# Reordering key-stack, bias-tile and normalisation work in the front phase of a fused transformer-and-experts kernel

## The chip, the cores and the metric

The program runs on all 8 cores of one Trainium2 chip. Cores 0 to 3 make up one die, cores 4 to 7 the other. Every core runs the same instructions on its own slice of rows, and no core waits for another. The metric is device time in microseconds (us) of the slowest core; lower is better.

## The reference, cut to what matters

Four images of 196 patches are embedded (a class token in front makes 197 places) and joined with 512 text tokens, so that each of B = 4 batches has T = 709 tokens of 128 features. Then follow one attention block and one expert block:

```
h = concat([tokens(image), text], axis=1)                 # 4 x 709 x 128
n = layernorm(h)                                          # no gain, no bias
q, k, v = split_heads(n @ w_qkv + b_qkv)                  # 8 heads of 16
att = softmax(q @ k.T * scale + bias[query - key]) @ v    # bias from a table, clipped at 128
x = layernorm(n + att @ w_out + b_out) * g1 + b1
h = h + layernorm(x + mlp(x)) * g2 + b2                   # erf gelu
h = h + top2_of_8_experts(layernorm(h))                   # each expert an LSTM over the 4 batches
```

## The kernel before, in words

Each core owns 90 query rows, but needs the keys and values of all 709 tokens of all four batches. The work is written engine by engine in raw instructions: each engine's program is a list in fixed order, and engines meet only through semaphores. So an instruction that waits holds back everything behind it on its own engine. DMAs are issued from SyncE (SP) and, for the image patches, from ScalarE (ACT); all DMAs of SP go through one queue, q1.

**Front phase** (`front_phase`, L385 to L1099). For each batch b: TensorE (PE) embeds the patches (`embed`), VectorE (DVE) sums tokens and takes statistics (`sum_tokens`), GpSimd (POOL) turns them into scale and shift (`norm_terms`), and the normalised tokens n1 are written by two engines: ACT writes tiles 0 to 3 (`apply`, L571, activations of L577) and DVE tiles 4 to 6 (`apply`, L798, L804). PE transposes them, ACT copies the transposes out (`copy_tokens`, L600), and PE projects keys, queries and values.

Scores are computed in two parts: ACT keeps the keys as a high part (`keep_keys`, L594) and DVE computes the remainder, the low part (`low_keys`, L812). SP then copies both parts, by four DMAs within on-chip memory of 177.5 KB each, into one stacked tile kS (`stack_keys`, L535 to L543): for part high, wait for it, issue two DMAs; for part low the same. POOL spreads the queries over heads (`spread_queries`, L706, L715).

Batches 0 and 1 are done densely ahead of the attention loop (`turn_dense`, `project_dense`, `values_dense`). Batches 2 and 3 are done in six pieces each inside the loop (`project_piece`, L978): piece 0 transposes the first four tiles of batch 2's n1 and waits for both `apply(2)` (L987, L988).

**The loop** (L1071 on PE, L660 on ACT, L884 on DVE) runs over 24 row tiles, n = 0 to 23, six to a batch (RT = 6; 120 rows of head and query each). For tile n: PE computes `scores(n)` (L1005; four matmuls of L1020), DVE adds bias tile n % 6 and takes the maximum (`bias_logits`, L841; L849), ACT takes the exponential (L668), PE transposes the result (`turn`, L1030), ACT and DVE copy it out. `scores(n)` for the first tile of a batch waits until the batch's stack has landed (L1014) and its queries are spread (L1013). `bias_logits(n)` for n < 6 waits until bias tile n has landed (L844).

The order on PE around the change (L1061 to L1083) is: embed all batches, transpose 0, project 0, transpose 1, project 1, values 0, scores(0), values 1, scores(1), piece 0, scores(2), piece 1, and so on. The order on ACT (L636 to L645) is: apply(0), copy_tokens(0), apply(1), keep_dense(0), copy_tokens(1), keep_dense(1), copy_values(0), copy_values(1), apply(2), then the loop. DVE (L852 to L870): sum_tokens(3), low_dense(1), one memset, apply(2), a cast, then the loop. SP (L517 to L562): weights, text, `rows`, six bias tiles of 332.3 KB, stack_keys(0), stack_keys(1), eight closing loads, stack_keys(2), expert biases and output weights, stack_keys(3), and last, once all pieces are projected, the expert weights Wi and Wh (2 MB each) into the memory that held the tokens.

**Expert phase** (`expert_phase`, L1102 on): 32 LSTM units and their outputs. The change doesn't touch it.

Of the kernel before, what the change touches and what calls it, by code (L numbers as in the profile page):

```python
# [48 lines left out]
RT = HEADS * NQ // ROWS  # L49
# [37 lines left out]
def every_partition(ap, n):  # L87
    return bass.AP(tensor=ap.tensor, offset=0, ap=[[0, P], [1, n]])
# [296 lines left out]
def front_phase(nc, d, keep, c, C, ps, loads):  # L385
# [5 lines left out]
    with ExitStack() as ctx:  # L391
# [22 lines left out]
        bias_in = tuple(S[f"bias_in{i}"] for i in range(RT))  # L414
# [55 lines left out]
        def turn_banks(b):  # L470
            return ps[:, 2 * BANK:4 * BANK] if b == 0 else ps[:, 0:2 * BANK]

        def kq_banks(b):
            return ps[:, 4 * BANK:6 * BANK] if b == 0 else ps[:, 2 * BANK:4 * BANK]
# [37 lines left out]
        def load_text(queue, b):  # L512
            queue.dma_start(h0[:, b, 1:PLACES, :], d["text"][b]).then_inc(text_in[b], 16)

        @block.sync
        def _(sp):
            sp.dma_start(w_tok[:, FULL, :], d["tok_W"][:, FULL, :]).then_inc(S["weights_in"], 16)  # L517
            sp.dma_start(patches[:, 0, MIDDLE, :], d["patches"][0][:, MIDDLE, :]).then_inc(patches_in[0], 16)
            sp.dma_start(w_tok[0:LAST_ROWS, PCH - 1, :], d["tok_W"][0:LAST_ROWS, PCH - 1, :]).then_inc(patches_in[0], 16)
            sp.dma_start(pos, d["pos"]).then_inc(S["vectors_early"], 16)  # L520
            sp.dma_start(add, d["add"]).then_inc(S["vectors_early"], 16)
            load_text(sp, 0)
            sp.dma_start(keep["ident"][:], d["ident"]).then_inc(S["ident_in"], 16)
            load_text(sp, 1)
            sp.dma_start(s["w_qkv"][:], d["w_qkv"]).then_inc(S["qkv_in"], 16)
            sp.dma_start(s["w_q"][:], d["w_q"]).then_inc(S["qkv_in"], 16)
            sp.dma_start(keep["cols"][:], d["cols"]).then_inc(S["cols_in"], 16)
            sp.dma_start(s["head_of"][:], d["head_of"]).then_inc(S["heads_in"], 16)
            load_text(sp, 2)
            load_text(sp, 3)  # L530
            sp.dma_start(keep["rows"][:], every_partition(d["rows"], ROWS_N)).then_inc(S["rows_in"], 16)
            for i in range(RT):
                sp.dma_start(s["bias"][:, i, :], d["bias"][:, i, :]).then_inc(bias_in[i], 16)

            def stack_keys(b):  # L535

                if b >= RING:
                    sp.wait_ge(S["s_psum"], RT * (b - RING + 1))
                for part, (src, ready) in enumerate(((s["k_hi"], S["k_hi_ready"]), (s["k_lo"], S["k_lo_ready"]))):
                    sp.wait_ge(ready, b + 1)  # L540
                    for g in range(GROUPS):
                        sp.dma_start(s["kS"][part * GD:(part + 1) * GD, g, b % RING, :].bitcast(F32),
                                     src[g * GD:(g + 1) * GD, b % 2, :].bitcast(F32)).then_inc(stacked[b % 2], 16)  # L543

            stack_keys(0)
            stack_keys(1)
            sp.dma_start(s["head_sum"][:], d["head_sum"]).then_inc(loads["closing"], 16)
            for name in ("b_v", "w_out", "w_mlp1", "w_mlp2", "router_w", "pick", "iota"):
                sp.dma_start(keep[name][:], d[name]).then_inc(loads["closing"], 16)
            stack_keys(2)  # L550
            for name in ("Wo", "b", "bo"):
                sp.dma_start(keep[name][:], d[name]).then_inc(loads["outputs"], 16)
            stack_keys(3)

            sp.wait_ge(S["kept"], B)
            sp.wait_ge(S["piece_psum"], PIECES_N)
            for name in ("Wi", "Wh"):
                sp.dma_start(keep[name][:], d[name]).then_inc(loads["experts"], 16)
            for parity in range(2):
                sp.wait_ge(stacked[parity], STACKS * B // 2)  # L560
            sp.wait_ge(loads["closing"], 16 * 8)
            sp.wait_ge(loads["experts"], 16 * 2)  # L562

        @block.scalar
        def _(act):
# [5 lines left out]
            def apply(b):  # L571

                if b >= 2:
                    act.wait_ge(S["n1_turned"], b - 1)
                act.wait_ge(S["shift_ready"], b + 1)
                for t in range(ACT_TILES):
                    ins = act.activation(n1[:, b % 2, t, :], h0[:, b, t, :], ACT.Identity, bias=s["shift"][:, b % 2, t:t + 1],  # L577
                                         scale=s["rstd"][:, b % 2, t:t + 1])
                ins.then_inc(S["normed_act"], 1)

            def keep_queries(b, bank, first):

                if b >= 2:
                    act.wait_ge(S["q_spread"], b - 1)
                for g in range(GROUPS):
                    ins = act.activation(s["qT_hi"][:, b % 2, g, :], bank[:, first + g * P:first + g * P + NQ], ACT.Identity,
                                         bias=keep["cols"][:, C_BQ + g:C_BQ + g + 1])
                return ins

            def keep_keys(b, bank, x, y):  # L590

                if b >= 2 and x == 0:
                    act.wait_ge(stacked[b % 2], STACKS)
                return act.activation(s["k_hi"][:, b % 2, x:y], bank, ACT.Identity, bias=keep["cols"][:, C_BK:C_BK + 1])  # L594
# [5 lines left out]
            def copy_tokens(b):  # L600

                act.wait_ge(S["n1_turned"], b + 1)
                act.activation(xT[:, b % 2, :], turn_banks(b)[:, 0:PLACES * P], ACT.Copy).then_inc(S["xT_ready"], 1)

            def keep_dense(b):

                act.wait_ge(S["kq_psum"], b + 1)
                keep_keys(b, kq_banks(b)[:, 0:TE], 0, TE).then_inc(S["k_hi_ready"], 1)
                keep_queries(b, kq_banks(b), TPAD).then_inc(S["q_hi_ready"], 1)

            def copy_values(b):

                act.wait_ge(S["v_psum"], b + 1)
                keep_values(b, v_banks, 0, NT).then_inc(S["v_ready"], 1)
# [24 lines left out]
            act.wait_ge(S["cols_in"], 16)  # L639
            keep_dense(0)  # L640
            copy_tokens(1)
            keep_dense(1)
            copy_values(0)
            copy_values(1)
            apply(2)  # L645
            act.wait_ge(S["tokens_psum"], B)

            def copy_turned(n):
# [125 lines left out]
        def _(dve):  # L774
# [6 lines left out]
            def sum_tokens(b):  # L781
                dve.wait_ge(text_in[b], 16)
                dve.wait_ge(S["tokens_psum"], b + 1)
                dve.tensor_tensor(h0[:, b, 0, :], tokens_psum(b, 0), pos[:, 0, :], ALU.add)
                dve.tensor_tensor(h0[0:IMG1, b, 1, :], tokens_psum(b, 1)[0:IMG1, :], pos[0:IMG1, 1, :], ALU.add)
                dve.wait_ge(S["own_text_ready"], b + 1)
                dve.tensor_tensor(h0[0:NQ, b, OWN, :], tokens_psum(b, 2)[0:NQ, :], h0[0:NQ, b, OWN, :], ALU.add
                                  ).then_inc(S["tokens_read"], 1)
                dve.wait_ge(S["tokens_read"], b + 1)
                norm_stats(dve, s, S, b, lambda t: h0[:, b, t, :], P, PLACES, TEXT_TILES)  # L790
# [7 lines left out]
            def apply(b):  # L798
                if b >= 2:
                    dve.wait_ge(S["n1_turned"], b - 1)  # L800
                    dve.wait_ge(S["kept"], b - 1)
                dve.wait_ge(S["rstd_ready"], b + 1)
                for t in range(ACT_TILES, PLACES):
                    ins = dve.tensor_scalar(n1[:, b % 2, t, :], h0[:, b, t, :], s["mom"][:, b % 2, t, 0:1], s["rstd"][:, b % 2, t:t + 1],  # L804
                                            ALU.subtract, ALU.mult)
                ins.then_inc(S["normed"], 1)
# [17 lines left out]
            def low_dense(b):  # L824
                dve.wait_ge(S["k_hi_ready"], b + 1)
                dve.wait_ge(S["q_hi_ready"], b + 1)
                low_queries(b, kq_banks(b), TPAD)
                low_keys(b, kq_banks(b)[:, 0:TE], 0, TE).then_inc(S["k_lo_ready"], 1)
# [32 lines left out]
            dve.wait_ge(S["cols_in"], 16)  # L861
            low_dense(0)
            sum_tokens(3)
            low_dense(1)
            dve.memset(logits_at(LOGIT_BUFS - 1)[:, T:TPAD], 0.0).then_inc(S["padded"], 1)
            apply(2)
            dve.wait_ge(S["padded"], 2)
            dve.wait_ge(S["ident_in"], 16)
            dve.wait_ge(S["rows_in"], 16)
# [735 lines left out]
```

## Time and profile before

| what | value |
|---|---|
| median of 3 runs | 202.65 us (200.95 to 203.87) |
| the profiled execution, device time | 203.31 us |
| span of its slowest core (core 3) | 201.2 us |
| spans of the eight cores | 191.8 to 201.2 us |
| PE / DVE / ACT / POOL busy on core 3 | 85% / 62% / 58% / 38% of the span |
| DMA traffic on core 3 | 16.81 MB, mean 84 GB/s |

A span runs from a core's first instruction to its last; the device time is 2.1 us above the slowest span. Instruction rows give start (us from the core's first instruction), duration (us), engine, line, operation, output<-inputs, count; in brackets stands the idle time of the engine just before it and what ended it. "SPq" and "ACTq" are issues of DMAs; a DMA lands later than it is issued.

### The profile page before, as it was taken

Reading aid. Unit: us, or ns where it says so; the run is one execution under the profiler, and the core shown is the slowest. Engines: PE = TensorE matmul, PEld = TensorE weight load, DVE = VectorE, ACT = ScalarE, POOL = GpSimd, SP = SyncE. Lnnn points to the kernel's source line nnn. Section 1 sums busy time; section 2 is a strip of 40 time slices with the busy share of each in tenths; the row PEclk is TensorE's granted clock in tenths of the full one; section 3 lists DMA queues with packets and bytes.
Section 4 is the critical chain, followed back from the end, with each engine's and each line's share of the span. In section 5 each row is a group of like instructions: output and inputs, shape, how many; then the busy total and the mean of one; then the engine's idle time right before and its main releaser. Section 6 shows DMA issues by size and latency. Waiting matters only on the chain. (4 is left out here: it accounts for less than half of the span.)

```text
span 201.2 us, 4465 instructions; the slowest of 8 cores (191.8 to 201.2 us)
## 1 busy us (share of the span) xinstructions
PE 170.9 (85%) x1521; PEld 148.3 (74%) x1521; DVE 124.1 (62%) x444; ACT 116.0 (58%) x314; POOL 76.4 (38%) x164
## 2 busy tenths in 40 slices
PE   6789496096789989999987769969889999999993
PEld 2689355084678779878875769759679889999992
DVE  4008758113586587888658731786848889965433
ACT  0200564019858657757861687837467778767561
POOL 0013778900351038124113241682632544434322
PEclk9999979759999999999999957999969999999999
DMA  6999999950081058960000000000000000000000
GB/s 168 267 296 281 240 229 203 221 117 0 5 212 44 3 145 244 327 270 3 0 3 0 0 5 0 2 0 3 0 0 0 5 2 11 3 0 9 3 0 20
DMA packets 7272, 16.81 MB, mean 84 GB/s; under 512 B 1746, under 2 KB 3426, under 8 KB 6994
## 3 DMA queue, kind: packets, MB, share of 16 engines
q1 hardware_dynamic: 6290, 14.11, 25.4%
q10 hardware_dynamic: 960, 2.43, 4.2%
q8 instruction: 12, 0.20, 0.4%
q14 instruction: 10, 0.08, 0.1%
HBM read 13.44 MB, written 0.18 MB: 68 GB/s over the span
## 5 line engine op out<-in xcount | busy, mean ns | idle before, releaser
L1226 ACT ACTIVATE e_gate<-ps,k_b 128x181 f32<-128x181 f32 (+3 forms) x120 | 39.1, 379 | 18.1 <-PE ps L1425 16.9
L1425 PE MATMUL ps<-k_n2T,k_Wi 128*128 128x90 f32 (+1 forms) x240 | 43.3, 277 | 0.0
L1425 PEld LDWEIGHTS ps<-k_n2T,k_Wi 128*128 128x128 f32 x240 | 39.6, 201 | 0.2
L1424 PE MATMUL ps<-e_start,k_Wh 128*128 128x181 f32 (+1 forms) x128 | 33.9, 348 | 2.6 <-DVE e_start L1330 2.6
L1285 POOL TENSOR_TENSOR e_ig<-e_gate 128x181 f32<-128x181 f32 (+2 forms) x24 | 11.2, 469 | 34.4 <-ACT e_gate L1226 34.4
L1020 PE MATMUL ps<-f_kS,f_q_hi 128*120 128x512 f32 (+1 forms) x48 | 18.3, 382 | 6.3 <-DMA f_kS<-f_k_lo 6.3
L1424 PEld LDWEIGHTS ps<-e_start,k_Wh 128*128 128x128 f32 x128 | 19.8, 195 | 5.1 <-DVE e_start L1330 3.3
L668 ACT ACTIVATE f_logits<-f_logits,f_top 120x709 f32<-120x709 f32 x18 | 16.0, 889 | 10.7 <-DVE f_top L849 10.7
L849 DVE CUSTOM_DVE_ANT_0 f_logits<-ps,f_bias 120x709 f32<-120x709 f32 x18 | 16.0, 894 | 3.6 <-issue 3.6
L1030 PE MATMUL ps<-k_ident,f_logits 120*128 120x120 f32 x108 | 14.8, 268 | 3.4 <-ACT f_shared L652 1.7
L916 PE MATMUL ps<-f_w_tok,f_shared 128*128 128x128 f32 (+5 forms) x120 | 14.2, 276 | 2.4 <-DMA f_shared<-in_patches 2.0
L916 PEld LDWEIGHTS ps<-f_w_tok,f_shared 128*128 128x128 f32 (+5 forms) x120 | 13.4, 163 | 3.4 <-DMA f_w_tok<-in_tok_W 1.8
L1030 PEld LDWEIGHTS ps<-k_ident,f_logits 120*128 120x128 f32 x108 | 11.6, 140 | 5.8 <-issue 2.4
L1020 PEld LDWEIGHTS ps<-f_kS,f_q_hi 128*120 128x120 f32 x48 | 9.2, 192 | 8.4 <-issue 6.4
L876 DVE COPY f_shared<-ps 128x360 f32<-128x360 f32 x24 | 12.7, 530 | 4.2 <-PE ps L1030 3.8
L1020 PE MATMUL ps<-f_kS,f_q_lo 128*120 128x512 f32 (+1 forms) x48 | 14.9, 344 | 0.0
L577 ACT ACTIVATE k_Wi<-k_Wh,f_shift,f_rstd 128x128 f32<-128x128 f32 x16 | 6.6, 486 | 14.3 <-POOL f_shift L729 14.3
L1442 PE MATMUL ps<-k_Wo,e_hs 128*90 128x128 f32 x64 | 12.3, 285 | 1.1 <-POOL e_hs L1294 1.0
L501 POOL TENSOR_TENSOR f_oT<-f_oT,f_inv 128x90 f32<-128x90 f32 x7 | 2.5, 363 | 27.2 <-DVE f_inv L882 27.1
L1424 PE MATMUL ps<-e_state,k_Wh 128*128 128x90 f32 x64 | 12.1, 271 | 0.0
L652 ACT ACTIVATE f_shared<-ps 128x360 f32<-128x360 f32 x24 | 11.2, 465 | 1.1 <-PE ps L1030 1.0
L796 DVE BATCH_NORM_STATS2 f_stats<-k_Wh 128x6 f32<-128x128 f32 x16 | 3.5, 278 | 13.2 <-DMA k_Wh<-in_text 13.2
(158 smaller groups left out, 370.8 us busy)
## 6 DMA issues: line engine op xcount, KB each, us to landing
k_Wi<-in_Wi SPq DMA_DIRECT2D x1, 2048.0 KB, 9.8
k_Wh<-in_Wh SPq DMA_DIRECT2D x1, 2048.0 KB, 14.9
f_bias<-in_bias SPq DMA_DIRECT2D x6, 332.3 KB, 18.3
f_shared<-in_patches ACTq DMA_DIRECT2D x3, 574.0 KB, 10.3
k_Wh<-in_text SPq DMA_DIRECT2D x4, 384.0 KB, 14.1
f_kS<-f_k_hi SPq DMA_DIRECT2D x8, 177.5 KB, 3.4
f_kS<-f_k_lo SPq DMA_DIRECT2D x8, 177.5 KB, 3.9
k_w_mlp<-in_w_mlp SPq DMA_DIRECT2D x2, 256.0 KB, 4.5
```

The source lines that it names most:

```text
L652: act.activation(probs_at(n, 0), turned_at(0), ACT.Copy).then_inc(S["turned_act"], 1)
L668: act.activation(logits_at(n)[:, 0:T], logits_at(n)[:, 0:T], ACT.Exp, bias=s["top"][:, n:n + 1], scale=-1.0).then_inc(S["exp_done"], 1)
L849: dve.tensor_tensor_reduce(logits_at(n)[:, 0:T], scores_at(n)[:, 0:T], s["bias"][:, n % RT, :], -1.0, HIGHEST, ALU.add, ALU.min, s["top"][ ...
L876: dve.tensor_copy(probs_at(n, 1), turned_at(1)).then_inc(S["turned_dve"], 1)
L916: return pe.matmul(tokens_psum(b, t)[0:m, :], patches[0:rows, b, k, first:first + m], w_tok[0:rows, k, :], start=k == 0, stop=k == PCH - 1)
L1020: ins = pe.matmul(scores_at(n)[:, x:y], q, s["kS"][:, g, b % RING, x:y], start=part == "q_hi", stop=part == "q_lo")
L1030: ins = pe.transpose(turned_at(half)[:, t, :], logits_at(n)[:, k0:k0 + P], keep["ident"][0:ROWS, 0:ROWS])
L1226: act.activation(gate(u, g), gate_psum(u, g), ACT.Tanh if g == GG else ACT.Sigmoid, bias=keep["b"][:, UNITS[u][1], g:g + 1]).then_inc(S["g ...
L1285: pool.tensor_tensor(s["ig"][:, rank(u) % 2, 0:WIDTH[st]], gate(u, IG), gate(u, GG), ALU.mult).then_inc(S["ig_ready"], 1)
L1424: pe.matmul(out, keep["Wh"][:, e, cols], begin(u, H), start=True, stop=False)
L1425: ins = pe.matmul(out[:, 0:x.shape[1]], keep["Wi"][:, e, cols], x, start=st == 0, stop=True)
L1442: ins = pe.matmul(y, s["hs"][:, e, st, :], keep["Wo"][:, e, :], start=False, stop=e == E - 1)
```

## The change

Bias tiles 0 and 1 are still issued ahead of the first key stack; tiles 2 to 5 are issued between the first stack and the second. ACT's apply(2) moves from behind copy_values(1) to between copy_tokens(1) and keep_dense(1). DVE's apply(2) moves from behind low_dense(1) and the memset to between sum_tokens(3) and low_dense(1). No instruction is added or removed.

```diff
@@ -512,6 +512,9 @@
+        def load_bias(queue, i):
+            queue.dma_start(s["bias"][:, i, :], d["bias"][:, i, :]).then_inc(bias_in[i], 16)
+
@@ -529,8 +532,8 @@
             sp.dma_start(keep["rows"][:], every_partition(d["rows"], ROWS_N)).then_inc(S["rows_in"], 16)
-            for i in range(RT):
-                sp.dma_start(s["bias"][:, i, :], d["bias"][:, i, :]).then_inc(bias_in[i], 16)
+            for i in range(2):
+                load_bias(sp, i)
@@ -543,6 +546,8 @@
             stack_keys(0)
+            for i in range(2, RT):
+                load_bias(sp, i)
             stack_keys(1)
@@ -639,10 +644,10 @@
             keep_dense(0)
             copy_tokens(1)
+            apply(2)
             keep_dense(1)
             copy_values(0)
             copy_values(1)
-            apply(2)
             act.wait_ge(S["tokens_psum"], B)
@@ -861,9 +866,9 @@
             low_dense(0)
             sum_tokens(3)
+            apply(2)
             low_dense(1)
             dve.memset(logits_at(LOGIT_BUFS - 1)[:, T:TPAD], 0.0).then_inc(S["padded"], 1)
-            apply(2)
             dve.wait_ge(S["padded"], 2)
```

## Rows read from the trace of the kernel before

**Rows 1.** Spans and mean granted TensorE clock, by core

```profile
core 0: 191.8 us, clock 0.982
core 1: 195.4 us, clock 0.965
...
core 3: 201.2 us, clock 0.949
core 4: 195.8 us, clock 0.948
```

**Rows 2.** Timeline of PE on core 3, around the loop's start

```profile
32.27 1.53 PE L950 MATMUL ps<-f_w_qkv,k_Wi 128*128 128x128 f32 x12
40.08 0.75 PE L1020 MATMUL ps<-f_kS,f_q_hi 128*120 128x512 f32 x1 [6.28 <-DMA f_kS<-f_k_lo]
...
46.77 0.63 PE L936 MATMUL ps<-k_ident,k_Wi 128*128 128x128 f32 x4 [1.48 <-ACT k_Wi L577]
...
57.73 0.47 PE L1020 MATMUL ps<-f_kS,f_q_hi 128*120 128x512 f32 x1
```

**Rows 3.** Windows of core 3: length, busy times, granted clock, DMA share, GB/s

```profile
40.08:45.29 5.21, 5.21 (x20) 4.60 (x20) 0.96 (x3) 1.02 (x2) 0.01 (x1) 0.53 0.56 123
...
145.00:150.00 5.00, 4.13 (x24) 3.87 (x25) 3.03 (x11) 2.66 (x9) 2.30 (x6) 0.74 0.00 0
```

**Rows 4.** The same work on core 0, in its window

```profile
35.65:38.56 2.91, 2.91 (x20) 2.52 (x20) 2.27 (x9) 0.62 (x1) 2.77 (x3) 1.00 0.83 207
```

**Rows 5.** Timeline of PE on core 0: its first scores

```profile
35.65 0.47 PE L1020 MATMUL ps<-f_kS,f_q_hi 128*120 128x512 f32 x1 [0.93 <-DMA f_kS<-f_k_lo]
```

**Rows 6.** Timeline of PE on core 1: first scores, first piece

```profile
36.19 0.46 PE L1020 MATMUL ps<-f_kS,f_q_hi 128*120 128x512 f32 x1 [1.86 <-DMA f_kS<-f_k_lo]
...
40.97 0.63 PE L936 MATMUL ps<-k_ident,k_Wi 128*128 128x128 f32 x4 [1.87 <-ACT k_Wi L577]
```

**Rows 7.** Timeline of PE on core 4: its first scores

```profile
36.21 0.46 PE L1020 MATMUL ps<-f_kS,f_q_hi 128*120 128x512 f32 x1 [2.33 <-DMA f_kS<-f_k_lo]
```

**Rows 8.** Issues of the bias tiles (line 533) on core 3

```profile
L533 SPq DMA_DIRECT2D f_bias<-in_bias x6: 607/1020/1875, 12.8 to 18.1; - x6
...
DMA to landing us min/median/max: 16.4/18.3/19.5
```

**Rows 9.** Timeline of SP on core 3: issues of the first stack

```profile
29.27 1.29 SPq L542 DMA_DIRECT2D f_kS<-f_k_hi  x2
31.27 1.09 SPq L542 DMA_DIRECT2D f_kS<-f_k_lo  x2
```

**Rows 10.** All 16 stack issues on core 3, time to landing

```profile
DMA to landing us min/median/max: 2.7/3.9/8.2
```

**Rows 11.** DMA issues of core 0 between 31.2 and 33.2 us, median to landing

```profile
f_kS<-f_k_lo SPq DMA_DIRECT2D x2, 177.5 KB, 2.7
```

**Rows 12.** Timeline of POOL on core 3

```profile
28.73 0.20 POOL L729 TENSOR_TENSOR f_shift<-f_less_mean,f_rstd 128x7 f32<-128x7 f32 x1
...
29.30 0.45 POOL L703 TENSOR_TENSOR k_h0b<-k_Wh,k_rows 90x128 f32<-90x128 f32 x1
...
32.73 1.39 POOL L715 TENSOR_TENSOR f_q_lo<-f_qT_lo,f_head_of 128x720 fp32r<-128x720 f32 x1
```

**Rows 13.** Timeline of ACT on core 3

```profile
29.58 0.93 ACT L603 ACTIVATE k_Wi<-ps 128x896 f32<-128x896 f32 x1
32.47 0.85 ACT L594 ACTIVATE f_k_hi<-ps,k_cols 128x710 fp32r<-128x710 f32 x1 [1.96 <-PE ps L944]
...
44.98 1.65 ACT L577 ACTIVATE k_Wi<-k_Wh,f_shift,f_rstd 128x128 f32<-128x128 f32 x4
```

**Rows 14.** Timeline of DVE on core 3

```profile
33.88 0.53 DVE L820 SCALAR_TENSOR_TENSOR f_qT_lo<-ps,k_cols,f_qT_hi 128x90 f32<-128x90 f32 x2 [0.73 <-ACT f_qT_hi L586]
...
35.26 0.80 DVE L804 TENSOR_SCALAR k_Wi<-k_Wh,f_mom,f_rstd 128x128 f32<-128x128 f32 x3
...
48.23 0.90 DVE L849 CUSTOM_DVE_ANT_0 f_logits<-ps,f_bias 120x709 f32<-120x709 f32 x1
```

## The prediction

> **What bounds the kernel now.** I read the spans by core first, since the time is that of the slowest. They run from 191.8 to 201.2 us, and core 3, the slowest, also has one of the lowest clocks [rows 1]. The profiled execution took 203.31 us, 2.1 us above that span, and 0.66 us above the median of the runs shown; I work on the profiled one.
>
> Then the timeline of TensorE (PE) on core 3, for the longest wait. The values of batch 0 end at 32.27 + 1.53 = 33.80, and scores(0) starts at 40.08 after 6.28 us of waiting for the low part of the first key stack [rows 2]. The issues of SP say why: high keys leave at 29.27, low keys at 31.27, so neither is late [rows 9]. But the six bias tiles were issued from 12.8 to 18.1 and took 16.4 to 19.5 us to land [rows 8]: the queue is full, and the last tile lands at about 18.1 + 19.2 = 37.3, ahead of the stack. The longest landing of a stack issue is 8.2 us, the shortest 2.7 [rows 10].
>
> Then the windows. The 5.21 us behind the wait ran at a granted clock of 0.53, near the lower level (1.2 GHz); the same matmuls took core 0 2.91 us at 1.00 (2.4 GHz) [rows 3, 4]. Core 0 had idled 0.93 us for the stack [rows 5], core 1 1.86 [rows 6], core 4 2.33 [rows 7]. So the wait costs core 3 twice, and other cores little.
>
> Last, piece 0: PE stands again, 1.48 us on core 3, 1.87 on core 1, waiting for ACT's normalisation of batch 2 [rows 2, 6]. That is the moved block, 1.65 us of ACT [rows 13].
>
> **The change part by part.**
>
> *Four bias tiles behind the first stack.* The second low-key issue starts at about 31.27 + 1.09/2 = 31.8. With four of the six tiles gone, tile 1 lands at about 12.8 + 16.4 = 29.2 plus one tile. The tiles' landings are spread over (37.3 - 29.2)/5 = 1.6 us each, so that is 30.8, before the low keys are issued. They then land as on core 0, 2.7 us after issue [rows 11]: 34.5, and PE follows by 34.7. The other condition, POOL's spread queries, is met at 32.73 + 1.39 = 34.1 [rows 12], so it is the next to be late, just under it. Bounds: 34.1 if the stack were free, 40.08 if it gains nothing. I take 34.7, the row of an undisturbed queue. Core 3 gains 5.4 us; its wait falls to 0.9, as on core 0. Core 1 gains 1.86 - 0.93 = 0.9, core 4 1.4, core 0 nothing.
>
> *The clock.* Cores with waits of 0.9 to 2.3 us ran the next stage at 1.00, so core 3 should too: 5.21 - 2.91 = 2.3 us [rows 3, 4]. Bounds: 0 to 2.3; I take 2.3.
>
> *What the tiles cost now.* They are issued behind the low keys, from about 32.4. Their landing isn't shown in this place. With nothing but the stack ahead, the nearest row is the pace of 1.6 us a tile: 36.1, 37.7, 39.3 and 41.0. Tile 2 is read by the addition that started at 48.23 [rows 14]; 9.1 us earlier (the whole gain of this core) that is 39.1, so it is in time by 3 us, and later tiles are asked for later, a row tile apart. The far bound is the old landing, 19.5 us: 51.9, and 12.8 us of stall; the near one 0. I take 0. The second stack moves behind the tiles: 41.0 plus its own 710 KB at the tiles' pace (3.4 us) is 44.4. It is wanted by scores(6), at 57.73 - 9.1 = 48.6 [rows 2], 4.2 us spare. If the four issues take 1.88 us each, the longest of before [rows 8], the stack issues end near 42.1, and with the longest landing of 8.2 [rows 10] it comes at 50.3, 1.7 late. I take 0. The eight closing loads go behind it, and their first reader stands behind scores(6) on PE, so they have more time than the stack. Stacks 2 and 3 and the expert weights wait for the loop and come earlier with it.
>
> The Trainium skill, "DMA: Bandwidth & Descriptors", section "Queues, rings and completion order", says that completion is not in order of issue, since a copy runs on several engines with a ring each. That speaks against the gain: a stack that may pass the tiles anyway isn't freed by moving them. The rows here speak against it: the stack that PE waited for until 40.08 came behind the last tile, at about 37.3, and not ahead of it [rows 2, 8]. By the rule alone the gain of 5.4 us would be 0, and the time that of the second rival below.
>
> *ACT's apply(2)* (1.65 us) goes into ACT's idle 1.96 us ahead of keys 1 [rows 13]. Its own conditions are met: scale and shift of batch 2 at 28.73 + 0.20, the transposes of batch 0 long before, and ACT comes free at 29.58 + 0.93 = 30.5. It ends at 32.1, keys 1 start at 32.47. Behind it wait keys 1, and for these DVE, SP and POOL; without the cover they would be up to 1.65 us later, which the spare of the second stack holds. What it frees: copy_values(1) ends where apply(2) began, 44.98 [rows 13], and scores(1) ends at 45.29, so piece 0 starts at once. Core 3 gains 1.4, core 1 1.65 to 1.8; I take 1.65. ACT's first exponential moves by as much, so the loop follows.
>
> *DVE's apply(2)* (0.80 us) goes into an idle of 0.73 us ahead of low keys 1 [rows 14], which start 0.07 us later, under the same spare. It waits for POOL to have kept batch 0, at about 29.30 + 0.45 [rows 12], three us before DVE comes to it. What it leaves, behind low keys 1, is time ahead of the loop that DVE spent waiting. Net 0.
>
> **Sum.** Core 3: 201.2 - 5.4 - 2.3 - 1.4 = 192.1. Core 1: 195.4 - 0.9 - 1.65 = 192.85. Core 4: 195.8 - 1.4 - 1.65 = 192.75. Core 0: 191.8 - 1.65 = 190.1. The slowest becomes core 1 or 4, 192.9, and with the 2.1 us around it 195.0 us. That is 8.3 us under the profiled execution and 3.8% under the median of 202.65.
>
> **The rivals.**
> - *The clock takes some back.* The granted clock also falls in the expert phase, on core 3 to 0.74 at 145 to 150 us [rows 3], and mean clocks differ from 0.948 to 0.982 between cores with the same program [rows 1]. If a core that starts the loop late also has these drops and one more in the loop's first pieces, it pays a further 2 to 4 us: about 198. For: eight cores, and the slowest counts. Against: the idle that came ahead of the drop on core 3 is mostly gone. The Trainium skill, "TensorE: Matmul & The Clock Gate", section "What's actually happening", says that the gate's watch runs free and isn't reset when a kernel starts; the differing clocks of like cores agree with that, and by it the drops would move to other cores rather than go.
> - *The change doesn't free the stack.* If what delays the low keys is not the tiles but the rate of copies within the chip, core 3 keeps 6.28 us and its clock drop, and gains only 1.4: 199.8, time 201.9, no difference. For: a stack issue can take 8.2 us. Against: 2.7 on core 0, where the tiles had landed.
> - *Slower: tile 2 arrives late.* If tiles issued behind the stack still need what they needed before, 17 us, tile 2 lands near 49 to 50 on core 1, whose addition then wants it at about 40. The loop would stall 10 us there: 192.9 + 10 + 2.1 = 205. It decides against the change when tile 2 lands more than some 15 us after its issue. Against: the 17 us are a queue of older loads, which have landed by then.
>
> **How the numbers follow.** Forecast 0.72, with its own range of 192.5 to 197.5 (no core with late drops at the low end, one with an extra drop at the high end). Clock 0.16, the stack not freed 0.08, late tiles 0.04. A measurement of this kernel tells about 2% from no change, so faster means under 198.6: the forecast and most of the clock case, 0.83. Within 2%: the rest of the clock case and the stack not freed, 0.13. Slower: 0.04. The range, 192.0 to 199.0, takes in the forecast and the clock case and leaves out some 0.15.
>
> **What would show it.** Right: on every core PE's wait ahead of scores(0) is about 1 us and ends with the stack or POOL's spread; the stage behind it takes 2.9 us at 1.00; no wait for ACT ahead of piece 0; DVE never waits for a bias tile; scores(6) doesn't wait for a DMA; ACT's idle ahead of keys 1 shrinks to about 0.3 us. Wrong: a wait of several us at scores(0) in spite of the move, a wait for in_bias at L849, a wait for the second stack at the tile that starts batch 1, or keys 1 more than 0.5 us later.

## The result, and the profile after

The changed kernel takes 195.11 us (median of 4 runs) against 202.73 us of the kernel before beside it: a ratio of 0.962, 95% interval 0.953 to 0.971, so faster by 3.8%. One of the four runs, 205.76 us, had a whole die at a lower clock; such runs are left out of the ratios here and below. The profiled execution took 195.06 us. Its spans by core:

```profile
core 0: 188.3 us, clock 0.991
core 1: 187.8 us, clock 1.000
...
core 3: 192.8 us, clock 0.965
core 4: 191.8 us, clock 0.964
...
core 7: 193.0 us, clock 0.965
```

Against [rows 1], core 3 comes down from 201.2 to 192.8, and cores 7 and 3 now end last. The order by clock is nearly the order by span: cores 0 and 1, near full clock, are some five us ahead of those at 0.965.

TensorE on core 3, as [rows 2]: start, duration, instruction, idle time ahead of it.

```profile
32.68 1.53 PE L955 MATMUL ps<-f_w_qkv,k_Wi 128*128 128x128 f32 x12
35.31 0.46 PE L1025 MATMUL ps<-f_kS,f_q_hi 128*120 128x512 f32 x1 [1.10 <-DMA f_kS<-f_k_lo]
...
38.47 0.66 PE L941 MATMUL ps<-k_ident,k_Wi 128*128 128x128 f32 x4 [0.24 <-ACT f_v L602]
...
49.45 0.47 PE L1025 MATMUL ps<-f_kS,f_q_hi 128*120 128x512 f32 x1
```

Three things are to be seen. The wait for the stack fell from 6.28 to 1.10 us. Ahead of piece 0 (line 941) PE waits 0.24 us, where it was 1.48, and the line named is no longer ACT's normalisation but its copy of the values (L602). And scores(6), the last row, starts with no wait: the second stack had landed. It comes 8.28 us earlier than before, though this execution began 0.41 us later (values 0 at 32.68 against 32.27).

The stage behind the wait, as [rows 3, 4]:

```profile
35.31:38.22 2.91, 2.91 (x20) 2.54 (x20) 2.23 (x8) 0.62 (x1) 2.77 (x4) 1.00 0.98 235
```

The same work that took core 3 5.21 us at 0.53 takes 2.91 us at a granted clock of 1.00 (2.4 GHz), as it had on core 0. The wait ahead of scores(0) is about 1 us on the other cores too: core 1 has 1.06 us, core 7, the slowest, 1.00.

ACT on core 3, as [rows 13]:

```profile
30.00 0.92 ACT L608 ACTIVATE k_Wi<-ps 128x896 f32<-128x896 f32 x1
30.81 1.64 ACT L582 ACTIVATE k_Wi<-k_Wh,f_shift,f_rstd 128x128 f32<-128x128 f32 x4
32.88 0.85 ACT L599 ACTIVATE f_k_hi<-ps,k_cols 128x710 fp32r<-128x710 f32 x1 [0.43 <-PE ps L949]
```

The moved block sits inside what was an idle time of 1.96 us; 0.43 us of it is left, and ACT still waits for PE there. Keys 1 start at 32.88, later than before by the 0.41 us that the whole front was.

DVE on core 3, as [rows 14]; L809 is the moved normalisation, L817 the low keys 1, L854 the addition of bias tile 2:

```profile
32.97 0.58 DVE L112 BATCH_NORM_AGGREGATE f_mom<-f_stats 128x2 f32<-128x6 f32 x7
33.46 1.64 DVE L809 TENSOR_SCALAR k_Wi<-k_Wh,f_mom,f_rstd 128x128 f32<-128x128 f32 x3
35.02 0.52 DVE L825 SCALAR_TENSOR_TENSOR f_qT_lo<-ps,k_cols,f_qT_hi 128x90 f32<-128x90 f32 x2
35.46 0.94 DVE L817 SCALAR_TENSOR_TENSOR f_k_lo<-ps,k_cols,f_k_hi 128x710 fp32r<-128x710 f32 x1
...
39.97 0.90 DVE L854 CUSTOM_DVE_ANT_0 f_logits<-ps,f_bias 120x709 f32<-120x709 f32 x1
```

Here is the first difference from what was foreseen: the block takes 1.64 us, twice its 0.80 of before. Low queries 1 start 2.14 us behind the high keys 1 (35.02 - 32.88), where it was 1.41 (33.88 - 32.47): 0.73 us later.

Issues of SP on core 7, the slowest, as [rows 8, 9], with the medians to landing of the second low keys and the first tiles, then of all stack issues, as [rows 10]:

```profile
31.94 1.09 SPq L545 DMA_DIRECT2D f_kS<-f_k_lo  x2
33.07 2.04 SPq L516 DMA_DIRECT2D f_bias<-in_bias  x4
35.16 1.74 SPq L545 DMA_DIRECT2D f_kS<-f_k_hi  x2
36.94 2.14 SPq L545 DMA_DIRECT2D f_kS<-f_k_lo  x2
```

```profile
f_bias<-in_bias SPq DMA_DIRECT2D x2, 332.3 KB, 5.8
...
f_kS<-f_k_lo SPq DMA_DIRECT2D x2, 177.5 KB, 9.4
...
DMA to landing us min/median/max: 2.7/4.0/10.1
```

On core 3 the tiles are issued at the same point, and the first of them, tile 2, lands after:

```profile
32.78 2.04 SPq L516 DMA_DIRECT2D f_bias<-in_bias  x4
...
f_bias<-in_bias SPq DMA_DIRECT2D x1, 332.3 KB, 4.3
```

The tiles are issued within 2 us and land soon enough. The second stack, behind them, is the slow one: on core 7 the last of its four issues leaves at 38.40 and takes 10.1 us, so it lands at 48.5. On this core scores(6) starts at 49.61, without a wait. The spare is 1.1 us there; on the other cores it lies between 0.8 (core 5) and 4.2 us (core 1), and on core 3 it is 3.1 us.

### The profile page after: what moved, and what is told of

Read it like the earlier page. It is cut to its first block and busy times, and to the rows that moved or that the text cites. A ratio compares the mean times of both kernels' runs of the same rounds, so it can differ in the third digit from the quotient of the medians.

```text
span 193.0 us, 4465 instructions; the slowest of 8 cores (187.8 to 193.0 us)
## 1 busy us (share of the span) xinstructions
PE 170.0 (88%) x1521; PEld 147.1 (76%) x1521; DVE 124.8 (65%) x444; ACT 115.6 (60%) x314; POOL 76.3 (40%) x164
## 5 line engine op out<-in xcount | busy, mean ns | idle before, releaser
L1025 PE MATMUL ps<-f_kS,f_q_hi 128*120 128x512 f32 (+1 forms) x48 | 17.6, 366 | 1.0 <-DMA f_kS<-f_k_lo 1.0
L854 DVE CUSTOM_DVE_ANT_0 f_logits<-ps,f_bias 120x709 f32<-120x709 f32 x18 | 16.0, 894 | 3.6 <-issue 3.6
L921 PE MATMUL ps<-f_w_tok,f_shared 128*128 128x128 f32 (+5 forms) x120 | 14.8, 280 | 2.7 <-DMA f_shared<-in_patches 2.5
L1025 PE MATMUL ps<-f_kS,f_q_lo 128*120 128x512 f32 (+1 forms) x48 | 14.2, 331 | 0.0
L1351 DVE TENSOR_TENSOR e_state<-e_gate,e_tc 128x181 f32<-128x181 f32 (+1 forms) x16 | 7.5, 468 | 5.9 <-ACT e_tc L1238 5.4
## 6 DMA issues: line engine op xcount, KB each, us to landing
f_kS<-f_k_hi SPq DMA_DIRECT2D x8, 177.5 KB, 3.8
f_kS<-f_k_lo SPq DMA_DIRECT2D x8, 177.5 KB, 4.6
```

Of the source, the lines that this page charges most:

```text
L854: dve.tensor_tensor_reduce(logits_at(n)[:, 0:T], scores_at(n)[:, 0:T], s["bias"][:, n % RT, :], -1.0, HIGHEST, ALU.add, ALU.min, s["top"][ ...
L921: return pe.matmul(tokens_psum(b, t)[0:m, :], patches[0:rows, b, k, first:first + m], w_tok[0:rows, k, :], start=k == 0, stop=k == PCH - 1)
L1025: ins = pe.matmul(scores_at(n)[:, x:y], q, s["kS"][:, g, b % RING, x:y], start=part == "q_hi", stop=part == "q_lo")
```

## The experiments

Times are medians. The runs were taken in three groups, each beside its own runs of the kernel before: E1 to E4 (before: 201.6 us), E5 to E8 (200.96), E9 to E12 (202.12). Each edit is shown against the changed kernel, only that of E4 against the kernel before. Line numbers shift by a few where an edit adds or takes lines.

**E1: only the bias tiles.** Tiles 2 to 5 behind the first stack, both apply(2) where they were.

```diff
-            apply(2)          # ACT: ahead of keep_dense(1)
             keep_dense(1)
             copy_values(0)
             copy_values(1)
+            apply(2)
...
-            apply(2)          # DVE: ahead of low_dense(1)
             low_dense(1)
             dve.memset(...)
+            apply(2)
```

> Bias tiles 2 to 5 behind the first stack, both normalisations of batch 2 in their old places. If the queue of bias tiles is what held the first stack (the prediction's step), scores(0) starts at 33.5 to 35.5 us on every core, the stage behind it takes 2.9 us at a granted clock of 1.00, and only ACT's block of 1.65 us is missing: PE waits 1.5 to 1.9 us for it ahead of piece 0, and the time is 195.1 + 1.65 = 196.8 us. If the stack is held by something else (the rate of copies within the chip), scores(0) stays at 38 to 40 us on the late cores and the time at 202 to 203.

Measured: 196.76 us (195.53 to 197.37), ratio 0.973 [0.962, 0.983]. Core 3:

```profile
34.52 0.46 PE L1025 MATMUL ps<-f_kS,f_q_hi 128*120 128x512 f32 x1 [1.01 <-DMA f_kS<-f_k_lo]
...
39.29 0.63 PE L941 MATMUL ps<-k_ident,k_Wi 128*128 128x128 f32 x4 [1.86 <-ACT k_Wi L582]
```

The tiles alone free the stack. The wait for ACT stays, 1.86 us. The rival that the stack is bound by the copies on the chip falls with this run: its source and its 177.5 KB are as before, and only what was ahead of it in the queue went.

**E2: only the two normalisations.** All six tiles ahead of the first stack again, as before.

```diff
-            for i in range(2):
+            for i in range(RT):
                 load_bias(sp, i)
...
-            for i in range(2, RT):
-                load_bias(sp, i)
             stack_keys(1)
```

> Both normalisations of batch 2 moved, all six bias tiles ahead of the first stack as before. By the prediction's sum core 3 gains only its 1.4 us: 202.7 - 1.4 = 201.3 us, scores(0) stays at 38 to 40 us on the late cores with a granted clock near 0.5 behind it, and the wait for ACT ahead of piece 0 is gone. If the normalisation were what carries the gain, 196 to 198. If ACT's or DVE's block delays keys 1 (its cover is 0.3 us), no gain: 202.7.

Measured: 199.65 us (197.89 to 200.19), ratio 0.984 [0.970, 0.998]. In its profile core 0 is the one that waits, and the window behind the wait is as core 3's was in [rows 3]:

```profile
38.81 0.75 PE L1023 MATMUL ps<-f_kS,f_q_hi 128*120 128x512 f32 x1 [5.47 <-POOL f_q_lo L718]
```

```profile
38.81:43.97 5.16, 5.16 (x20) 4.72 (x21) 0.96 (x3) 0.97 (x2) 0.68 (x2) 0.50 0.81 166
```

The profile names POOL, but POOL had spread these queries by 33.66 on that core; what landed last was the stack. So the long wait and the lower clock (1.2 GHz) behind it go together, on whichever core has them; neither belongs to core 3. The profile of before had it too: cores 5, 6 and 7 waited 6.77, 5.27 and 5.58 us there, and their first matmul took 0.75 us like that of core 3, where cores with short waits have 0.46 or 0.47. Piece 0 follows at 43.97 without a wait. The normalisations are worth 1.95 us by the medians, where some 1.4 were expected.

**E3: the change without DVE's part.** DVE's apply(2) back behind low_dense(1) and the memset; all else as changed.

```diff
-            apply(2)
             low_dense(1)
             dve.memset(...)
+            apply(2)
```

> The changed kernel with DVE's normalisation of batch 2 put back behind low keys 1. The prediction costs DVE's part at nothing: DVE ends its block near 36 us, ACT's copy_values(1) near 38, so piece 0 still starts at once and the time is 195.1 us, as with the whole change. If DVE's part is on the path, piece 0 waits for DVE 0.5 to 0.8 us and the time is 195.7 to 196.

Measured: 195.12 us (194.53 to 196.13), ratio 0.967 [0.958, 0.976], as the whole change. Core 3:

```profile
34.58 0.53 DVE L825 SCALAR_TENSOR_TENSOR f_qT_lo<-ps,k_cols,f_qT_hi 128x90 f32<-128x90 f32 x2 [0.73 <-ACT f_qT_hi L591]
35.03 0.95 DVE L817 SCALAR_TENSOR_TENSOR f_k_lo<-ps,k_cols,f_k_hi 128x710 fp32r<-128x710 f32 x1
...
35.96 0.80 DVE L809 TENSOR_SCALAR k_Wi<-k_Wh,f_mom,f_rstd 128x128 f32<-128x128 f32 x3
```

In its old place the block takes 0.80 us and the idle 0.73 us is back. Neither changes the time: DVE's part is worth nothing that can be measured. And E3 differs from E1 by ACT's part alone: 196.76 - 195.12 = 1.64 us by the medians, though the slowest run of E3 is above the fastest of E1.

**E4: the kernel before, with the clock held up through the wait.** 24 matmuls whose results nobody reads, between the low keys and scores(0).

```diff
+            pe.wait_ge(S["k_lo_ready"], 1)
+            keep_busy(pe, keep, ps[:, 4 * BANK:5 * BANK], 24)
             scores(0)
```

> The kernel before, with 24 empty matmuls of 512 columns (0.24 us each, 5.8 us) on PE ahead of scores(0), so that PE is busy while the stack lands; they compute nothing that is used. Prices the clock's part (2.3 us) apart from the wait. If idling is what brought the clock down, the stage from scores(0) to the end of scores(1) takes 2.9 us at 1.00 on every core instead of 5.2 at 0.53; scores(0) starts near 39.7 to 40 us everywhere, so cores 1 and 4 lose 3.6 us and core 3 gains 2.3: slowest near 199.5, time 201 to 202 us. If the clock falls there whatever PE does, the late cores keep 5.2 us and the others join them: 204 to 206.

Measured: 201.93 us (201.26 to 203.33), ratio 1.005 [1.002, 1.009]. The stage behind scores(0) on core 7:

```profile
37.27:40.18 2.91, 2.91 (x21) 2.53 (x20) 0.96 (x3) 0.62 (x1) 1.22 (x3) 1.00 1.06 236
```

The stage is quick, here and on every core but core 1: a PE kept busy through the wait keeps its clock. The time doesn't price the clock by itself, as the 24 matmuls (5.34 us) outlast the wait on five cores: on core 0 the stack had landed at 36.1, and they held scores(0) back to 40.08; cores 2 and 3 were held back 2.8 and 2.5 us. Cores 1, 3 and 4 also lose their clock a few us later, between 41 and 49. What the late cores gained and the early ones lost came to nothing in the time of the slowest.

**E5: all six tiles behind the first stack.** What a late tile costs.

```diff
-            for i in range(2):
-                load_bias(sp, i)
             stack_keys(0)
-            for i in range(2, RT):
+            for i in range(RT):
                 load_bias(sp, i)
```

> The changed kernel with bias tiles 0 and 1 behind the first stack too. In the changed kernel the first tile behind the stack landed at 35.8 to 38.5 us and the next each 1.3 to 2.6 us later. The first addition wants tile 0 at about 36.3, the second tile 1 at 38.2. If landing is what counts, DVE waits 1 to 2 us for tile 0 and again for tile 1, and the time is 196 to 197.5 us. If tiles behind the stack are in time anyway, 195.1.

Measured: 197.52 us (196.51 to 198.57), ratio 0.983 [0.974, 0.991]. Tile 0 landed at 35.3 to 39.6. DVE on core 4:

```profile
39.63 0.89 DVE L852 CUSTOM_DVE_ANT_0 f_logits<-ps,f_bias 120x709 f32<-120x709 f32 x1 [2.66 <-issue]
```

"issue" is how the profile names a wait whose releaser it doesn't see; what lands then is tile 0. The next two additions on this core wait 0.6 us each. The time is 2.1 to 2.4 us above the changed kernel's medians (195.45 in E9, 195.11 at first).

**E6: the four tiles behind the second stack.**

```diff
             stack_keys(0)
+            stack_keys(1)
             for i in range(2, RT):
                 load_bias(sp, i)
-            stack_keys(1)
```

> The changed kernel with tiles 2 to 5 behind the second stack instead of between the stacks. The second stack then lands near 39 us instead of 44 to 48, and has 9 us to spare; but its low part can't be issued before 35.3 to 36.5, so tile 2 leaves near 36.5 to 37.5 and lands near 40 to 41, where its addition wants it at 39.5 to 40. Expected: a wait of about 1 us for tile 2, time 195.5 to 196.5. If the thin spare of the second stack (0.8 us on the profile's core 7) cost something in the changed kernel, 194.5 instead.

Measured: 198.46 us (196.98 to 199.69), ratio 0.988 [0.982, 0.994]: slower than expected. Core 3:

```profile
42.73 0.89 DVE L854 CUSTOM_DVE_ANT_0 f_logits<-ps,f_bias 120x709 f32<-120x709 f32 x1 [4.09 <-issue]
```

The second stack landed early (37.7 to 41.3), but tile 2 only at 39.5 to 44.7, on most cores later than the 40 to 41 expected, and DVE stood 2.4 to 4.6 us for it, 4.09 on core 3. SP issued the tiles at 37.01 on core 3 in place of 32.78, and DVE's wait is nearly that difference. This is the slower rival's mechanism at less than half of its size: once tile 2 is late, the loop pays.

**E7: the eight closing loads ahead of the second stack.** How much spare the second stack has.

```diff
-            stack_keys(1)
             sp.dma_start(s["head_sum"][:], d["head_sum"])...
             for name in ("b_v", "w_out", ...):
                 sp.dma_start(keep[name][:], d[name])...
+            stack_keys(1)
```

> The changed kernel with the eight closing loads (841 KB, 8 issues) ahead of the second stack. Measures the second stack's spare. By the prediction's sum (4.2 us spare) it would land 3 to 4 us later, at 48 to 49, about when scores(6) wants it: 195.1 to 195.5. By the changed kernel's trace (landing at 43.7 to 48.5, wanted at 48 to 49.6) it lands at 48 to 52, scores(6) waits 1 to 3 us for it, and the time is 196 to 198.

Measured: 195.75 us (194.59 to 197.68), ratio 0.970 [0.962, 0.978]. The stack landed at 46 to 51.9. scores(6) on core 1:

```profile
50.73 0.61 PE L1025 MATMUL ps<-f_kS,f_q_hi 128*120 128x512 f32 x1 [1.78 <-POOL f_q_lo L720]
```

POOL had spread these queries by 39, so the wait is for the stack, which landed at 50.64 by the trace. Cores 1, 3 and 4 wait 1.0 to 1.8 us, core 6 0.4, the others not at all. Counted from scores(0), the stack's last issue leaves 4.8 to 5.7 us later than in the changed kernel on the four that wait, and 1.9 to 2.6 us later on the four that don't. The time itself is not told apart from the changed kernel's by these runs.

**E8: the changed kernel with a gap in the expert phase filled.** Cores 7 and 1 of the changed kernel are 5.2 us apart. Windows of core 3 (one that ends late) and then core 1, columns as [rows 3]:

```profile
105.00:110.00 5.00, 2.80 (x19) 2.35 (x19) 3.70 (x22) 3.89 (x17) 2.97 (x6) 0.81 0.02 5
110.00:115.00 5.00, 5.00 (x23) 5.00 (x23) 0.01 (x1) 4.49 (x10) 0.30 (x2) 0.50 0.00 0
```

```profile
105.00:110.00 5.00, 3.48 (x28) 3.24 (x29) 2.49 (x14) 4.42 (x14) 2.20 (x4) 1.00 0.02 5
110.00:115.00 5.00, 4.70 (x38) 4.02 (x38) 1.21 (x4) 4.97 (x19) 1.34 (x4) 1.00 0.00 0
```

Core 3 is at 0.50 (1.2 GHz) from 110 to 115 and issues 23 matmul instructions where core 1 issues 38 at 1.00. Cores 2, 3, 4 and 7 have such a drop for about 7 us, core 5 for 3.5. In this stretch stands one gap on PE, which ends at 109.18 on core 7 and at 107.46 on core 1, where no drop follows (core 1):

```profile
107.46 0.26 PE L222 MATMUL ps<-k_ident_b,c_rt 90*32 90x90 bf16 x2 [1.52 <-DVE c_rt L377]
```

On cores 3 and 7 the clock falls within this gap, on core 5 just behind it. On cores 2 and 4 it had fallen before: core 2 was at a mean of 0.68 ahead of its gap, which lasts from 107.89 to 108.98.

```profile
106.50:107.50 1.00, 1.00 (x8) 1.00 (x8) 0.90 (x8) 0.68 (x3) 0.00 (x0) 0.68 0.09 16
```

So the gap can't be what lowers the clock everywhere. The edit fills it with six matmuls whose results nobody reads:

```diff
                 if u == 2:
+                    keep_busy(pe, keep, bank4, 6)
                     turn_routes(pe, keep, c, C, bank6, 0)
```

> The changed kernel with 6 empty matmuls (1.5 us) on PE in its wait of 1.52 us for the first routes, at the start of the expert phase; they compute nothing that is used. The cores that end late (2, 3, 4, 7: 191.8 to 193.0 us) are those whose granted clock stood at 0.5 at some 106 to 115 us and again near 138 to 142; core 1 never fell and ended at 187.8. If idling at the routes brings the clock down, the drops go and the slowest core comes to 189 to 190: 191.5 us. If it is due to the other gaps there, 195, as before, or up to 0.3 more for the matmuls.

Measured: 193.38 us (192.2 to 195.19), ratio 0.965 [0.955, 0.975]; in its profile all cores stand between 187.3 and 190.1 us, at clocks of 0.982 to 1.000.

**E9 and E10: the changed kernel and E8's once more, side by side**, in five rounds.

> The changed kernel itself, once more, as the common measure for the next three on the same chip. By the prediction 195 us; whatever the slowest core is, its first scores start at 33.5 to 36 us, and what sets it apart from the fastest core is the granted clock behind 100 us (5 us between the profile's cores 1 and 7).

> The kernel with 6 empty matmuls ahead of the first routes, beside the changed kernel on the same chip. If the drops in the expert phase are what the changed kernel's slowest core loses, and idling at the routes is their main cause: 1.5 to 3 us under the changed kernel. If the drops only move to other places: no difference.

Measured: the changed kernel 195.45 us (194.59 to 196.12), ratio 0.970 [0.963, 0.978]; with the filled gap 193.37 us (192.84 to 195.69), ratio 0.963 [0.955, 0.971]. The intervals against before overlap, so the 2 us between the medians rest on the second thing that was counted: the clocks. E10 on core 6, where the filling takes 1.46 us (L209) and leaves 0.22 of the gap:

```profile
108.05 1.46 PE L209 MATMUL ps<-k_still 128*128 128x512 bf16 x6
...
109.72 0.26 PE L222 MATMUL ps<-k_ident_b,c_rt 90*32 90x90 bf16 x2 [0.22 <-DVE c_rt L377]
```

The windows of core 4, of E9 and then of E10:

```profile
105.00:110.00 5.00, 3.10 (x15) 2.73 (x16) 3.19 (x17) 3.91 (x13) 2.53 (x5) 0.63 0.02 5
110.00:115.00 5.00, 5.00 (x33) 5.00 (x32) 0.34 (x1) 4.49 (x14) 0.46 (x2) 0.69 0.00 0
```

```profile
105.00:110.00 5.00, 4.10 (x29) 2.90 (x29) 3.87 (x24) 3.96 (x17) 2.89 (x6) 1.00 0.02 5
110.00:115.00 5.00, 4.70 (x39) 4.43 (x39) 0.33 (x1) 4.96 (x12) 0.72 (x3) 1.00 0.00 0
```

Over the seven runs of the changed kernel in the ratios (56 core spans), 19 spans have a mean clock of 0.990 or more and average 188.7 us; 15 have 0.966 or less and average 192.6 us. Over the eight of E8 and E10 (64 spans), 47 are at 0.990 or more, 189.1 us on average, and none at 0.966 or less; over all ten of their runs it is one of 80. The spans at 0.990 or more differ by 0.4 us, so the filling costs little.

The profiles show how. In the two of the changed kernel (the first and E9) the clock falls between 106 and 109.5 us on nine of sixteen cores. On six of these it falls ahead of the gap, as on E9's core 4 above (low from 106.3, with PE idle from 106.9), and stays low until 113 or 114. In those of E8 and E10 it falls there on three of sixteen, also ahead of the gap, and is back by 109.3. The filling so takes away the drops that begin at the gap and shortens those that begin ahead of it; what begins the latter isn't shown.

**E11: three more gaps filled.** As E10, with one more such matmul at the end of the front phase, one ahead of the routing and two ahead of the turned tokens.

```diff
-            keep_busy(pe, keep, ps[:, 2 * BANK:3 * BANK], 6)
+            keep_busy(pe, keep, ps[:, 2 * BANK:3 * BANK], 7)
...
+            keep_busy(pe, keep, bank4, 1)
             route(pe, keep, C, bank6, 0)
...
                 if u == 1:
+                    keep_busy(pe, keep, bank4, 2)
```

> The same with the smaller gaps there filled too: one more empty matmul at the end of the front phase, one ahead of the routing, two ahead of the second group's turned tokens. Where the six alone left drops at 105 to 109 us on cores 4 and 6, these should go: slowest core near 189, 0.5 to 1.5 us under the kernel with six, 2.5 to 4 under the changed kernel. If the empty matmuls themselves come onto the path, up to 1 us more than with six.

Measured: 194.37 us (192.93 to 195.14), ratio 0.963 [0.955, 0.971]. The expected gain over E10 didn't come; core 3 still had a drop at 138 to 142 us in the profile.

**E12: as E11, with tiles 4 and 5 behind the second stack**, which gives that stack more spare.

```diff
-            for i in range(2, RT):
+            for i in range(2, 4):
                 load_bias(sp, i)
             stack_keys(1)
+            for i in range(4, RT):
+                load_bias(sp, i)
```

> The same, and bias tiles 4 and 5 moved on behind the second stack, tiles 2 and 3 staying between the stacks. The second stack then lands near 41 to 45 instead of 44 to 48.5, tiles 4 and 5 near 44 to 47, where their additions want them at 47 to 50. If the spare of the second stack (0.8 to 4 us) is never overdrawn in the changed kernel, no difference to the kernel before this one; if it is in some runs, up to 0.5 us less and fewer high runs.

Measured: 193.81 us (192.33 to 194.72), ratio 0.962 [0.956, 0.969]: not told apart from E10 or E11. The best version measured is that of E8 and E10, simply the change with six matmuls more.

## Why the prediction was right, and where it was not

The time, 195.1 against 195.0, and the mechanism of the front came out as forecast. Two terms were mis-sized, and the step that names the slowest core was wrong, so part of the agreement of the total is chance.

- *The stack's wait.* Forecast for core 3: 6.28 to 0.9, 5.4 gained. Measured: 1.10, 5.2 gained; core 1 0.8 against 0.9. E1 shows that the tiles do it alone. Two readings of before were off. That the wait costs other cores little held for cores 0, 1, 2 and 4 only: cores 5, 6 and 7 waited 5.3 to 6.8 us as well. And the queue was no strict line: on core 3 the first stack's last part, issued at 31.77, landed at 39.95 (8.2 us), behind the last tile (37.3), but also behind three parts of the second stack that were issued after it (37.2, 38.1 and 39.2). That moving the tiles frees it is what E1 shows, not the order in the queue.
- *The clock behind it.* Forecast 2.3 us on core 3, the far end of its bounds. Measured 5.21 - 2.91 = 2.3. E2 shows the same drop on another core with the same wait; E4 shows that a PE kept busy through the wait keeps its clock; it doesn't price the 2.3 us.
- *ACT's apply(2).* Forecast 1.65 us on most cores; E3 against E1 gives 1.64 by the medians, and the wait for piece 0 goes from 1.86 (E1) to 0.24. "Piece 0 starts at once" is a quarter of a us off: it waits 0.24 us for copy_values(1). The cover in ACT's idle time held, with 0.43 us left where 0.3 was forecast.
- *DVE's apply(2).* The net of 0 was right (E3), its working was not. The term was 0.80 us into 0.73 idle, so low keys 1 0.07 later; the block took 1.64 us and they came 0.73 later. The spare of the second stack hid it. Why it took twice as long is in the last section.
- *Tiles in their new place.* On core 3 tile 2 was issued at 32.78, landed 4.3 us later (the two rows of core 3's issues above), at 37.1, and was read at 39.97; the forecast was 36.1 and 39.1. No tile was waited for. The slower rival was excluded with less room than thought: E6 moved the tiles by one stack, DVE waited up to 4.6 us, and the time was some 3 us longer.
- *The second stack's spare.* Forecast for core 3: 4.2 us (landing at 44.4); this term was mis-sized. On core 3 it landed at 46.4, wanted at 49.45; on core 7 at 48.5, wanted at 49.61. The pace of 1.6 us a tile was read from a stretch in which a queue of older loads drained; the four tiles landed 2.0 us apart on core 3. Here 1.33 MB of tiles and 0.71 MB of stack share the way, and the stack's own issues took up to 10.1 us, more than the longest of before. The sum survived because the value taken for the wait, 0, held by 0.8 us or more on every core. In E7 four cores overdrew the margin, by 0.4 to 1.8 us.
- *The slowest core.* This step failed. The sums gave cores 1 and 4 as the last, at 192.85 and 192.75, with core 0 at 190.1 and core 3 at 192.1. Core 3 came at 192.8, core 4 at 191.8, but core 1 at 187.8, the fastest of all, core 0 at 188.3, and core 7 the last at 193.0. The sums took each core's expert phase over unchanged from one execution, drops of the clock included, and these don't belong to a core: in the seven runs in the ratios the slowest was core 7, 1, 6, 2, 5, 7 and 3 in turn, each time at a mean clock of 0.973 or less. What sets the maximum is that some core has them in every run, at 192.4 to 193.9 us. Of the 5.05 us by which core 1 came under its sum, 3.6 lie behind scores(6) (139.9 us from there to the end, 143.5 before), and 1.6 ahead of the wait, where its values 0 ended at 32.70 in place of 34.33: the front's own start varies between executions too. Core 7, which ended last, stood in no sum, as cores 2, 5 and 6 did not.
- *The rival about the clock* had this mechanism and the wrong price: the drops move between cores, but were already in the 192.9 that the sum had from cores 1 and 4, so they took back nothing further. The Trainium skill, "TensorE: Matmul & The Clock Gate", section "What's actually happening", says that the gate's watch runs free and isn't reset when a kernel starts. The trace agrees in that like cores with the same 1.52 us gap differ: core 1 stayed at 1.00, core 3 fell to 0.50. That the watch's phase is the cause no run here shows; that the gap has a part in it, E8 and E10 do.

Left open: what raises the stack's landing to 10 us in detail (tiles against the stack's own parts), what lowers the clock at 105 to 107 us, ahead of the gap, and the drops at 137 to 142 us, which E11 didn't wholly remove.

## What to carry to other kernels

In a full queue, the place of a load among the issues weighs on when it lands: a transfer within the chip that PE waits for goes ahead of loads that are read a row tile each later, but only as far as the first of them is still in time, and then the next transfer of the queue has to be priced with the landings of a loaded queue. A per-core sum over eight cores should not carry a core's clock drops over as if they were its own: take the fastest core's phase, and add the price of the drops to whichever core is last. A short gap on PE in a stretch where some cores lose 4 us to the clock is worth filling with matmuls that nobody reads, and the clock's row in fine windows tells whether the fall begins there or earlier.

## What the runs showed of the hardware that was not expected

DVE's moved block had the same three instructions as before and took 1.64 us in place of 0.80. All twelve of these instructions on core 3 (duration in ns: least, median, most), and POOL at that time:

```profile
L809 DVE TENSOR_SCALAR k_Wi<-k_Wh,f_mom,f_rstd x12: 314/340/1126, 21.8 to 44.1; 128x128 f32<-128x128 f32 x12
```

```profile
33.12 1.39 POOL L720 TENSOR_TENSOR f_q_lo<-f_qT_lo,f_head_of 128x720 fp32r<-128x720 f32 x1
```

One instruction took 1126 ns, the median 340. It is the first of the block: 33.46 + 1.13 = 34.59, and POOL's spread queries, begun before it, end at 33.12 + 1.39 = 34.51. On core 7 the picture is the same: the block starts at 33.74, 1.64 us long, and POOL runs from 33.40 to 34.79. POOL lost nothing, its 1.39 us are those of [rows 12]. In E3 the same block stands after POOL's end and takes 0.80. In E7 on core 0 it begins sooner, while POOL still spreads the high queries:

```profile
31.73 2.32 DVE L809 TENSOR_SCALAR k_Wi<-k_Wh,f_mom,f_rstd 128x128 f32<-128x128 f32 x3
```

```profile
30.70 1.40 POOL L720 TENSOR_TENSOR f_q_hi<-f_qT_hi,f_head_of 128x720 fp32r<-128x720 f32 x1
32.05 1.40 POOL L720 TENSOR_TENSOR f_q_lo<-f_qT_lo,f_head_of 128x720 fp32r<-128x720 f32 x1
```

There its first instruction takes 1804 ns and again ends 0.09 us behind POOL's second. On all eight cores of the changed kernel the distance is 0.08 to 0.10 us, wherever the block began. So DVE's instruction stood until POOL's was done; no run moved POOL's work alone. The Trainium skill, "SBUF — State Buffer", section "Who interferes with whom", says that DVE's tensor_scalar in its two-port mode shares a pair of ports with GpSimd, and that whichever issues first holds the pair for its whole instruction. The rows agree with it: 1126 ns against 340, ending 0.08 us behind POOL's; whether the instruction ran in that mode they don't show. Moving work of DVE into an idle time should so be priced by what POOL does in it.
